# Attention logits of a graph layer as a linear part plus a bend: where each part is computed

## The chip, the cores and the metric

The kernel runs on one core of a Trainium2 chip. A core has five engines that run side by side and wait for each other through semaphores: TensorE (PE, matrix products into PSUM), VectorE (DVE), ScalarE (ACT), GpSimd (POOL) and SyncE (SP, which here only issues DMAs). The metric is the device time of one execution in microseconds (us); the median of three runs of the kernel before is 2187.97 us (2185.05 to 2188.51).

## The reference

A graph attention layer with 6250 nodes, 100,000 edges sorted by dst, 128 features, 8 heads of 16:

```
h  = max(layernorm(x), 0)
hidden = h[src] @ ni_w.T + ni_b + h[dst] @ nj_w.T + nj_b + edge @ e_w.T + e_b   # [E, 128]
hidden = where(hidden >= 0, hidden, 0.2 * hidden)
logit  = einsum('ehd,hd->eh', hidden.reshape(E, 8, 16), attn)                   # [E, 8]
score  = softmax of logit over the edges of one src
msg    = concat(h[dst], edge) @ msg_w.T + msg_b, each head times its score
out    = x + segment_sum(msg, src) @ out_w.T + out_b
```

## The kernel before

It has stages that follow one another, each a function with its own engine programs and a barrier behind it.

- `tables` (to about 145 us): layernorm, the projections of the nodes (`w_node`, three blocks of 128 columns: for src, for dst, for the message), and the tables from which edges are put in order of src. VectorE does most of it in a written order.
- `buckets` (to 205 us): edges are counted by bucket of 128 src nodes; a bucket's edges are later read in units of 256 rows.
- `edges` (to 1250 us; the scatter stage): 196 groups of 512 edges. For each, SyncE loads the edge features and a window of 128 dst rows; TensorE turns the features, multiplies by `w_edge` (L929) and adds the dst part by a one-hot product (L935); ScalarE copies the result to `rows` in SBUF (`to_rows`, L874). A row has two halves: the hidden part (without the src term) and the message, each 128 floats and 4 spare ones; column D of the first holds the src id. VectorE finds each edge's place (`find_place`, L974 to L993) and GpSimd scatters the rows to DRAM by 4 indirect DMAs a group (`scatter`, L824). There are R = 4 buffers of `rows`; `find_place` writes `place` and the id of a group only when the scatter four groups earlier has landed (`scattered`).
- `logits` (to 1746 us): 224 groups of 4 tiles of 128 edges, in order of src. SyncE loads the first half rows (`half`, two DMAs a group, L1036, into W = 8 buffers). GpSimd subtracts the bucket's base from the ids (`node_in_bucket`, L1144). TensorE spreads these ids over the lanes (`spread`, L1088); ScalarE makes the one-hot matrix from them (`distance` L1120, `one_hot` L1126); TensorE multiplies it with the src table, split in three bf16 parts (L1106), and adds the half row by an fp32 product with the identity (L1109; together `hidden`). ScalarE copies the sum from PSUM (L1134), VectorE makes the leaky relu (`leak`, L1174), GpSimd multiplies by attn (`scale`, L1154), VectorE sums each head (`head_sums`, L1180).
- `spread_of_logits`, `maxima` (left out at run time when logits lie close), `sums` (to 2085 us; exp, weighing, sums per node) and `output`.

The order on each engine is written out: `staggered(engine, n, [(lag, step), ...], W)` runs, in slot s, every listed step for group s - lag, in the order of the list. An engine carries out its program strictly in that order; a step that waits holds up all that follows on its engine. TensorE's list in `logits` is `[(0, spread), (2, hidden)]`, ScalarE's `[(0, distance), (1, one_hot), (3, copy_hidden)]`, GpSimd's `[(0, node_in_bucket), (5, scale)]`, VectorE's `[(3, add_half), (4, leak), (6, head_sums)]`, where `add_half` returns at once, since `on_tensor(u)` is true for every group. The sums stand in 4 PSUM banks (`hid_ps`), `spread` uses 4 others. A load into a `half` buffer waits for `summed`, the end of `hidden` eight groups earlier.

Of the kernel before, what the change touches and what calls it, by code (L numbers as in the profile page):

```python
# [41 lines left out]
SLOPE = 0.2  # L42


class Plan:


    def __init__(self, n_nodes, n_edges, dim, heads):
# [18 lines left out]
        self.HALF = dim + 4  # L67
# [33 lines left out]
def gnn_kernel(nc, x, src, dst, edge_attr, w_node, w_edge, w_out, ni_b, nj_b, e_b, msg_b, out_b,  # L101
# [5 lines left out]
    with ExitStack() as whole:  # L107
# [48 lines left out]
        t.attn = sb("attn", [P, D])  # L156
        t.out_bias = sb("out_bias", [P, D])
# [85 lines left out]
def tables(nc, pl, t):  # L243
    D, NT = pl.D, pl.NT
    META = pl.EG // 2
    with ExitStack() as ctx:
# [8 lines left out]
        bias_in = sb("bias_in", [P, 2, D])  # L255
        stats = sb("stats", [P, NT * 6])
# [21 lines left out]
        weights_loaded = sem("weights_loaded")  # L278
        bias_loaded = sem("bias_loaded")
# [21 lines left out]
        with nc.Block() as block:  # L301
# [84 lines left out]
            def _(pe):  # L386
# [10 lines left out]
                pe.wait_ge(weights_loaded, 16 * 5)  # L397
# [16 lines left out]
            def _(dve):  # L414
# [45 lines left out]
                chain.then(nc.vector.memset(bias[:, D:2 * D], 0.0))  # L460
                dve.wait_ge(std_ready, 1)
# [230 lines left out]
def edges(nc, pl, t):  # L692
# [8 lines left out]
    with ExitStack() as ctx:  # L701
# [32 lines left out]
        rows_ready, scattered, placed = map(sems, ("rows_ready", "scattered", "placed"))  # L734
# [29 lines left out]
        with nc.Block() as block:  # L764
# [32 lines left out]
            def _(pool):  # L797
# [20 lines left out]
                def scatter(after, u):  # L818
# [3 lines left out]
                    pool.wait_ge(rows_ready[u], after)  # L822
                    for j in range(J):
# [123 lines left out]
            def _(dve):  # L947
# [24 lines left out]
                def find_place(i, u):  # L972
# [19 lines left out]
                    v.tensor_copy(rows[:, u, D:J * pl.ROW:pl.ROW],  # L992
                                  t.id1[:, ds(col, J)]).then_inc(ids_ready[u], 1)  # L993

# [11 lines left out]
                def program(near):  # L1006
                    if near:
                        staggered(dve, N_IT, [(0, one_hot), (0, split_window), (0, split_rest),
                                              (1, find_place)])
                    else:  # L1010
                        staggered(dve, N_IT, [(1, find_place), (1, add_gathered)])
# [29 lines left out]
def logits(nc, pl, t):  # L1041
# [3 lines left out]
    with ExitStack() as ctx:  # L1045
# [3 lines left out]
        def sems(name):  # L1049
# [6 lines left out]
        hid = sb("hid", [P, W, J * D])  # L1056
        loaded, rel_ready, rel_spread, away_ready, one_t_ready = map(
            sems, ("half_loaded", "rel_ready", "rel_spread", "away_ready", "one_t_ready"))
        summed, evicted, leaky, scaled, logit_ready = map(
            sems, ("hidden_summed", "hidden_evicted", "leaky_ready", "hidden_scaled",  # L1060
                   "logit_ready"))
# [5 lines left out]
        def on_tensor(u):  # L1067
            return u >= 0

        with nc.Block() as block:  # L1070
            @block.sync
            def _(sp):
                rows_of = OfUnits(nc, sp, "row", t.unit_row, pl.E)

                def load(i, u):
                    starts = rows_of.of_group(i, u)
                    wait_used(sp, summed[u] if on_tensor(u) else evicted[u], i)
# [5 lines left out]
            def _(pe):  # L1083
# [29 lines left out]
                staggered(pe, N_IT, [(0, spread), (2, hidden)], W)  # L1113

            @block.scalar
            def _(act):
# [12 lines left out]
                def copy_hidden(i, u):  # L1129
                    if not on_tensor(u):  # L1130
                        return
                    act.wait_ge(summed[u], i + 1)
                    wait_used(act, logit_ready[u], i)
# [509 lines left out]
```

## Time and profile before

| | |
|---|---|
| median of 3 runs | 2187.97 us (2185.05 to 2188.51) |
| profiled execution | 2184.51 us, span 2182.5 us, mean granted TensorE clock 0.947 |
| busy share of the span | PE 81%, PEld (weight loads) 66%, DVE 59%, ACT 42%, POOL 63% |
| scatter stage | first scatter issued at 219.29 us, last at 1240.98 us |
| logits stage | first load at 1249.87 us, last matmul at 1742.7 us |

Times in the profile count from the start of the span. PE is a matmul, PEld a weight load, which runs ahead of and beside matmuls; their ends are modelled. In a timeline each row has the start in us, the duration in us, the engine, the line, the operation, what it writes and reads, how many instructions the row merges, and in brackets how long the engine was idle before and what released it ("issue" is no wait that the profile shows). The clock is given as a share of 2.4 GHz: 1.00 is 2.4 GHz, 0.50 is 1.2 GHz.

### The profile page before, as it was taken

Reading aid. Unit: us, or ns where it says so; the run is one execution under the profiler, and the core shown is the slowest. Engines: PE = TensorE matmul, PEld = TensorE weight load, DVE = VectorE, ACT = ScalarE, POOL = GpSimd, SP = SyncE. Lnnn points to the kernel's source line nnn. Section 1 sums busy time; section 2 is a strip of 40 time slices with the busy share of each in tenths; the row PEclk is TensorE's granted clock in tenths of the full one; section 3 lists DMA queues with packets and bytes.
Section 4 is the critical chain, followed back from the end, with each engine's and each line's share of the span. In section 5 each row is a group of like instructions: output and inputs, shape, how many; then the busy total and the mean of one; then the engine's idle time right before and its main releaser. Section 6 shows DMA issues by size and latency. Waiting matters only on the chain. (4 is left out here: it accounts for less than half of the span.)

```text
span 2182.5 us, 56169 instructions
## 1 busy us (share of the span) xinstructions
PE 1765.9 (81%) x15339; PEld 1432.2 (66%) x15340; DVE 1297.7 (59%) x3298; ACT 906.2 (42%) x1589; POOL 1381.2 (63%) x1698
## 2 busy tenths in 40 slices
PE   0553988888888888888888399999999948888878
PEld 0222766666666666666666299999999837777755
DVE  3984655555555555555555145555555678888832
ACT  0100434343434343433434178888888712222211
POOL 0000777777777777777777567777777737777700
PEclk9986999999999999999999799999999969999955
DMA  3111555555555555555555255555555347777721
GB/s 93 67 53 39 187 179 177 182 179 181 177 183 175 183 176 182 178 183 176 181 178 180 89 140 124 125 126 125 125 124 125 88 121 195 193 195 194 180 71 47
DMA packets 358180, 320.56 MB, mean 147 GB/s; under 512 B 35946, under 2 KB 304556, under 8 KB 358146
## 3 DMA queue, kind: packets, MB, share of 16 engines
q1 hardware_dynamic: 258290, 184.34, 31.7%
q0 software_dynamic: 37632, 105.65, 13.2%
q10 hardware_dynamic: 62224, 30.16, 5.5%
q8 instruction: 15, 0.25, 0.1%
q14 instruction: 19, 0.16, 0.0%
HBM read 204.39 MB, written 116.00 MB: 147 GB/s over the span
## 5 line engine op out<-in xcount | busy, mean ns | idle before, releaser
L824 POOL DMA_INDIRECT sorted_rows<-rows,place x784 | 784.0, 1000 | 248.7 <-issue 185.6
L929 PE MATMUL psum<-w_edge,feat_t 128*128 128x256 f32 x1568 | 478.5, 387 | 0.0
L874 ACT COPY rows<-psum 128x1024 f32<-128x1024 f32 x196 | 198.5, 1013 | 571.1 <-DMA sorted_rows<-rows,place 357.6
L935 PE MATMUL psum<-windows,dst_hot_t 128*128 128x256 bf16 x2352 | 395.8, 276 | 0.0
L1109 PE MATMUL psum<-half,ident 128*128 128x128 f32 x1792 | 392.6, 301 | 0.0
L1154 POOL TENSOR_TENSOR hid<-hid,attn 128x512 f32<-128x512 f32 x224 | 285.2, 1273 | 132.3 <-DVE hid L1174 132.3
L935 PEld LDWEIGHTS psum<-windows,dst_hot_t 128*128 128x128 bf16 x2352 | 227.4, 97 | 128.4 <-issue 1.1
L1467 PE MATMUL psum<-wm,one_s 128*128 128x136 f32 x1792 | 267.5, 293 | 46.5 <-DVE one_s L1484 41.6
L1452 POOL TENSOR_TENSOR wm<-msg,wm 128x512 f32<-128x512 f32 x224 | 235.9, 1058 | 93.4 <-ACT wm L1430 89.9
L1174 DVE SCALAR_TENSOR_TENSOR hid<-psum,hid 128x512 f32<-128x512 f32 x224 | 155.0, 692 | 235.3 <-ACT hid L1134 235.3
L1467 PEld LDWEIGHTS psum<-wm,one_s 128*128 128x128 f32 x1792 | 224.2, 191 | 89.7 <-issue 74.2
L1109 PEld LDWEIGHTS psum<-half,ident 128*128 128x128 f32 x1792 | 271.0, 191 | 0.0
L990 DVE TENSOR_TENSOR place<-place_f,pad_off 128x4 int32<-128x4 f32 x196 | 33.3, 170 | 395.8 <-DMA sorted_rows<-rows,place 395.3
L1106 PE MATMUL psum<-nodes,one_t 128*128 x1792 | 255.3, 220 | 0.0
L929 PEld LDWEIGHTS psum<-w_edge,feat_t 128*128 128x128 f32 x1568 | 236.8, 188 | 10.8
L1120 ACT ACTIVATE away<-psum,less_p 128x512 bf16<-128x512 f32 x224 | 153.9, 687 | 119.9 <-PE psum L1088 119.9
L899 PE MATMUL psum<-ident_bf,dst_hot 128*128 128x128 bf16 x784 | 78.1, 222 | 154.3 <-DVE dst_hot L956 154.1
L1106 PE MATMUL psum<-node_a,one_t 128*128 x896 | 199.1, 222 | 2.3 <-issue 0.2
L899 PEld LDWEIGHTS psum<-ident_bf,dst_hot 128*128 128x128 bf16 x784 | 45.5, 98 | 198.0 <-DVE dst_hot L956 197.7
L1430 ACT ACTIVATE wm<-shared,less_top 128x32 f32 (+1 forms) x224 | 71.9, 321 | 227.8 <-PE psum L1467 226.5
L1126 ACT ACTIVATE one_t<-away,ones 128x512 bf16<-128x512 bf16 x224 | 159.3, 711 | 0.0
L1496 DVE TENSOR_TENSOR nodes<-nodes,psum 128x136 f32 x448 | 131.8, 294 | 40.0 <-PE psum L1467 1.7
(167 smaller groups left out, 2753.6 us busy)
## 6 DMA issues: line engine op xcount, KB each, us to landing
half<-sorted_rows SPq DMA_DIRECT2D x448, 132.0 KB, 2.6
feat<-in_edge_attr SPq DMA_DIRECT2D x195, 256.0 KB
msg<-sorted_rows ACTq DMA_DIRECT2D x224, 128.0 KB, 3.4
msg<-sorted_rows SPq DMA_DIRECT2D x224, 128.0 KB, 3.4
windows<-dst_table SPq DMA_DIRECT2D x196, 128.0 KB, 2.1
sorted_rows<-rows,place POOLq DMA_INDIRECT x784
dst_table<-bm_out SPq DMA_DIRECT2D x50, 128.0 KB, 1.7
out<-xs SPq DMA_DIRECT2D x4, 640.0 KB
```

The costliest lines, as they stand in the source:

```text
L824: nc.gpsimd.indirect_dma_start(out=t.rows[:, :], out_offset=bass.IndirectOffsetOnAxis(ap=place[:, u, j:j + 1], axis=0), in_=rows[:, u, j * ...
L874: nc.scalar.copy(rows_view(u), prod_view(u)).then_inc(rows_ready[u], 1)
L929: last = nc.tensor.matmul(to, feat_t[:, u % 2, j * P:(j + 1) * P], t.w_edge[:, :], start=True, stop=not near)
L935: last = nc.tensor.matmul(to, dst_hot_t[:, u % 2, j * P:(j + 1) * P], part, start=False, stop=k == 2)
L1106: last = nc.tensor.matmul(to, one_t[:, u, j * P:(j + 1) * P], part, start=k == 0, stop=k == 2 and not on_tensor(u))
L1109: last = nc.tensor.matmul(to, t.ident[:, :], half[:, u, j * H2:j * H2 + D], start=False, stop=True)
L1120: nc.scalar.activation(away[:, u % 2, :], rel_ps[u], ACT.Abs, bias=t.less_p[:, :]).then_inc(away_ready[u], 1)
L1126: nc.scalar.activation(one_t[:, u, :], away[:, u % 2, :], ACT.Relu, bias=t.ones[:, 0:1], scale=-1.0).then_inc(one_t_ready[u], 1)
L1154: nc.gpsimd.tensor_tensor(h, h, under(t.attn[:, :], J), ALU.mult).then_inc(scaled[u], 1)
L1174: v.scalar_tensor_tensor(hid[:, u, :], hid_ps[u] if on_tensor(u) else hid[:, u, :], SLOPE, hid[:, u, :], ALU.mult, ALU.max).then_inc(leaky ...
L1452: nc.gpsimd.tensor_tensor(tiles[:, :, 0:D].rearrange("p j (h d) -> p j h d", d=HD), msg[:, u, :].rearrange("p (j h d) -> p j h d", j=J, d=HD),
L1467: last = nc.tensor.matmul(sum_ps[u][:, (j // K) * WM:(j // K + 1) * WM], one[:, u, j * P:(j + 1) * P], wm[:, u % 4, j * WM:(j + 1) * WM], ...
```

## The change

Leaky relu times attn of one number z with weight a is written as u + c max(u, 0) with u = s z. For a > 0, s = 0.2 a and c = 4; for a < 0, s = a and c = -0.8. The scaling by s goes into the weights (`w_node`, `w_edge`, the biases) in `tables`. The part linear in u is summed per head and edge, but only over what `rows` holds (dst and edge), in `edges`. In `logits` the src part with the biases is added as before, hidden is now u, and the sum over a head of c max(u, 0) is added to the stored sum.

(The src term of the linear part is left out: it is the same for all edges of one src and one head, so the softmax over the edges of a src does not depend on it.)

What the code does:

- `tables`: eight VectorE instructions, before the reciprocal of the deviation, make `slope` and `t.bend` (c, in place of attn) and scale the weights; TensorE's first product waits for them (`weights_scaled`).
- A half row is 140 floats (128, 8 sums, 4 spare), before 132; the id stands behind the sums (`pl.ID`).
- `edges`: VectorE's `line` sums each head of a group's first half rows into `rows`, with lag 2, after `rows_ready`; the scatter waits for it.
- `logits`: ScalarE's copy, the leak and GpSimd's scale are gone. `hidden` has lag 3. In every fourth group (u % 4 == 3) the identity product is left out and VectorE adds the half row to the sum, PSUM to PSUM (`add_half`). `bend` is c max(u, 0) from PSUM to SBUF, `head_bends` the sum by head, `add_line` adds the stored sum. A load into a `half` buffer waits for `summed` and for `logit_ready`, which `add_line` sets.

```diff
+RISE = 1.0 / SLOPE - 1.0
+FALL = 1.0 - SLOPE
...
-        self.HALF = dim + 4
+        self.LIN = dim
+        self.ID = dim + heads
+        self.HALF = dim + heads + 4
...
-                pe.wait_ge(weights_loaded, 16 * 5)
+                pe.wait_ge(weights_scaled, 1)
...
+                dve.wait_ge(weights_loaded, 16 * 5)
+                chain.then(nc.vector.scalar_tensor_tensor(slope[:, :], t.attn[:, :], SLOPE, t.attn[:, :],
+                                                          ALU.mult, ALU.min))
+                nc.vector.tensor_tensor(bias[:, 0:D], bias[:, 0:D], slope[:, :], ALU.mult)
+                nc.vector.tensor_tensor(t.w_edge[:, 0:D], t.w_edge[:, 0:D], slope[:, :], ALU.mult)
+                nc.vector.tensor_scalar(fall[:, :], t.attn[:, :], 0.0, FALL, ALU.is_lt, ALU.mult)
+                chain.then(nc.vector.tensor_tensor(
+                    w_node[:, 0:2 * D].rearrange("p (k d) -> p k d", k=2), ..., under(slope[:, :], 2), ALU.mult))
+                chain.then(nc.vector.tensor_scalar(t.bend[:, :], t.attn[:, :], 0.0, RISE, ALU.is_gt, ALU.mult))
+                chain.then(nc.vector.tensor_tensor(t.bend[:, :], t.bend[:, :], fall[:, :], ALU.subtract))
+                nc.vector.tensor_copy(fall[:, 0:1], t.bend[:, 0:1]).then_inc(weights_scaled, 1)
...
# edges
+                    pool.wait_ge(line_ready[u], after)                     # in scatter
...
+                def line(i, u):
+                    dve.wait_ge(rows_ready[u], i + 1)
+                    tiles = rows[:, u, :].rearrange("p (j f) -> p j f", f=pl.ROW)
+                    v.tensor_reduce(tiles[:, :, pl.LIN:pl.LIN + pl.H],
+                                    tiles[:, :, 0:D].rearrange("p j (h d) -> p j h d", d=pl.HD),
+                                    AX.X, ALU.add).then_inc(line_ready[u], 1)
...
-                                              (1, find_place)])
+                                              (1, find_place), (2, line)])
...
# logits
         def on_tensor(u):
-            return u >= 0
+            return u % 4 != 3
...
-                    wait_used(sp, summed[u] if on_tensor(u) else evicted[u], i)
+                    wait_used(sp, summed[u], i)
+                    wait_used(sp, logit_ready[u], i)
...
-                    wait_back(pe, leaky if on_tensor(u) else evicted, i, u, 4)
+                    wait_back(pe, bent_ready, i, u, 4)
...
-                staggered(pe, N_IT, [(0, spread), (2, hidden)], W)
+                staggered(pe, N_IT, [(0, spread), (3, hidden)], W)
...
-                staggered(act, N_IT, [(0, distance), (1, one_hot), (3, copy_hidden)], W)
+                staggered(act, N_IT, [(0, distance), (1, one_hot)], W)
...
-                staggered(pool, N_IT, [(0, node_in_bucket), (5, scale)], W)
+                staggered(pool, N_IT, [(0, node_in_bucket)], W)
...
                     dve.wait_ge(summed[u], i + 1)                           # add_half
+                    tiles = hid_ps[u].rearrange("p (j d) -> p j d", d=D)
+                    v.tensor_tensor(tiles, tiles, half[...][:, :, 0:D], ALU.add).then_inc(half_added[u], 1)
+
+                def bend(i, u):
+                    dve.wait_ge(summed[u] if on_tensor(u) else half_added[u], i + 1)
+                    wait_used(dve, bends_ready[u], i)
+                    v.scalar_tensor_tensor(bent[:, u, :]..., hid_ps[u]..., 0.0, under(t.bend[:, :], J),
+                                           ALU.max, ALU.mult).then_inc(bent_ready[u], 1)
+
+                def head_bends(i, u):
+                    dve.wait_ge(bent_ready[u], i + 1)
                     wait_used(dve, logit_ready[u], i)
+                    v.tensor_reduce(bends[:, u, :], bent[:, u, :]..., AX.X, ALU.add).then_inc(bends_ready[u], 1)
+
+                def add_line(i, u):
+                    dve.wait_ge(bends_ready[u], i + 1)
+                    v.tensor_tensor(t.logits[...], half[...][:, :, pl.LIN:pl.LIN + H], bends[:, u, :]...,
+                                    ALU.add).then_inc(logit_ready[u], 1)
+
+                staggered(dve, N_IT, [(4, add_half), (5, bend), (6, head_bends), (7, add_line)], W)
-                staggered(dve, N_IT, [(3, add_half), (4, leak), (6, head_sums)], W)
```

## Rows read from the trace of the kernel before

**Rows 1.** Stretches: start:end, us, busy us per engine, clock, DMA share, GB/s

```profile
400.00:700.00 300.00, 251.26 (x2251) 195.09 (x2249) 166.14 (x521) 120.63 (x174) 229.58 (x232) 1.00 0.54 180
1400.00:1600.00 200.00, 199.15 (x2222) 185.08 (x2221) 118.66 (x185) 164.12 (x279) 145.85 (x277) 1.00 0.52 125
```

**Rows 2.** Groups by line: busy us, mean ns | idle before, releasers

```profile
L824 POOL DMA_INDIRECT sorted_rows<-rows,place x784 | 784.0, 1000 | 248.7 <-issue 185.6 <-ACT rows L874 49.3 <-DVE rows L992 13.4
...
L990 DVE TENSOR_TENSOR place<-place_f,pad_off 128x4 int32<-128x4 f32 x196 | 33.3, 170 | 395.8 <-DMA sorted_rows<-rows,place 395.3 <-DVE place_f L986 0.2
```

**Rows 3.** Timeline of the logits stage: TensorE's slots and VectorE's pace

```profile
1500.76 0.32 PEld L1088 LDWEIGHTS psum<-ident_bf,rel_bf 128*128 128x128 bf16 x4
...
1501.09 0.69 DVE L1174 SCALAR_TENSOR_TENSOR hid<-psum,hid 128x512 f32<-128x512 f32 x1 [1.05 <-ACT hid L1134]
...
1501.70 0.68 DVE L1180 TENSOR_REDUCE shared<-hid 128x512 f32 x1
...
1502.41 0.30 PEld L1109 LDWEIGHTS psum<-half,ident 128*128 128x128 f32 x2
...
1502.63 0.10 PEld L1106 LDWEIGHTS psum<-node_a,one_t 128*128 128x128 bf16 x1
...
1503.08 0.32 PEld L1088 LDWEIGHTS psum<-ident_bf,rel_bf 128*128 128x128 bf16 x4
...
1503.19 0.39 PE L1088 MATMUL psum<-ident_bf,rel_bf 128*128 128x128 bf16 x4
...
1505.09 0.32 PEld L1088 LDWEIGHTS psum<-ident_bf,rel_bf 128*128 128x128 bf16 x4
```

**Rows 4.** SyncE's own waits: us in total, times, longest us

```profile
SPq L1036 <- PE psum L1109: 77.6, 184, 0.5
```

**Rows 5.** Instructions up to 603.75 us: L824 (GpSimd), then L990 (VectorE)

```profile
0.00:603.75 603.75, 295.15 (x294) 0.95 0.43 138
...
0.00:603.75 603.75, 12.81 (x76) 0.95 0.43 138
```

**Rows 6.** Timeline of the scatter stage: scatters, place writes, a bf16 one-hot

```profile
601.87 0.98 POOL L824 DMA_INDIRECT sorted_rows<-rows,place  x1 [0.30 <-issue]
...
603.81 0.16 DVE L990 TENSOR_TENSOR place<-place_f,pad_off 128x4 int32<-128x4 f32 x1 [2.82 <-DMA sorted_rows<-rows,place]
...
604.08 0.69 DVE L956 TENSOR_TENSOR dst_hot<-dst_rel,lane_bf 128x512 bf16<-128x512 bf16 x1
604.44 1.19 POOL L824 DMA_INDIRECT sorted_rows<-rows,place  x1 [0.30 <-DVE rows L992]
...
608.58 0.16 DVE L990 TENSOR_TENSOR place<-place_f,pad_off 128x4 int32<-128x4 f32 x1 [1.81 <-DMA sorted_rows<-rows,place]
```

**Rows 7.** Timeline of the logits stage's first groups; last row a stretch there

```profile
1249.87 14.28 SPq L1036 DMA_DIRECT2D half<-sorted_rows  x17
...
1253.74 0.34 PEld L1088 LDWEIGHTS psum<-ident_bf,rel_bf 128*128 128x128 bf16 x4 [33.12 <-POOL rel_bf L1144]
1258.44 0.15 PEld L1106 LDWEIGHTS psum<-node_a,one_t 128*128 128x128 bf16 x1
...
1259.30 0.15 PEld L1106 LDWEIGHTS psum<-node_a,one_t 128*128 128x128 bf16 x1
...
1256.00:1262.00 6.00, 4.80 (x32) 4.26 (x32) 0.00 (x0) 2.61 (x5) 1.03 (x6) 0.50 0.64 155
```

**Rows 8.** The tile half: from issue to landing of its DMAs

```profile
DMA to landing us min/median/max: 2.4/2.6/4.1
```

**Rows 9.** Timeline of the first scatter: VectorE's second id write, GpSimd

```profile
219.04 0.17 DVE L992 COPY rows<-id 128x4 f32<-128x4 f32 x1
...
219.29 1.54 POOL L824 DMA_INDIRECT sorted_rows<-rows,place  x1 [9.99 <-ACT rows L874]
```

**Rows 10.** The tables stage: a stretch, and a neighbour of the added instructions

```profile
70.00:120.00 50.00, 27.18 (x92) 11.65 (x93) 50.00 (x111) 8.41 (x31) 0.00 (x0) 1.00 0.23 79
...
63.13 0.34 DVE L467 TENSOR_SCALAR normed<-nodes,mean_x,rstd 128x128 f32<-128x128 f32 x1
```

More of the change, by code:

```diff
@@ L156, in gnn_kernel @@
         t.attn = sb("attn", [P, D])
+        t.bend = t.attn
         t.out_bias = sb("out_bias", [P, D])
@@ L460, in _ @@
                 chain.then(nc.vector.memset(bias[:, D:2 * D], 0.0))
+                dve.wait_ge(weights_loaded, 16 * 5)
[5 more added lines that the diff above has]
+                chain.then(nc.vector.tensor_tensor(
+                    w_node[:, 0:2 * D].rearrange("p (k d) -> p k d", k=2),
+                    w_node[:, 0:2 * D].rearrange("p (k d) -> p k d", k=2),
+                    under(slope[:, :], 2), ALU.mult))
+                chain.then(nc.vector.tensor_scalar(t.bend[:, :], t.attn[:, :], 0.0, RISE, ALU.is_gt, ALU.mult))
+                chain.then(nc.vector.tensor_tensor(t.bend[:, :], t.bend[:, :], fall[:, :],
+                                                   ALU.subtract))
+                nc.vector.tensor_copy(fall[:, 0:1], t.bend[:, 0:1]).then_inc(weights_scaled, 1)
                 dve.wait_ge(std_ready, 1)
@@ L733, in edges @@
                    "ids_ready"))
-        rows_ready, scattered, placed = map(sems, ("rows_ready", "scattered", "placed"))
+        rows_ready, line_ready, scattered, placed = map(
+            sems, ("rows_ready", "line_ready", "scattered", "placed"))
         next_ready = sem("next_row_ready")
@@ L1178, in head_sums @@
-                def head_sums(i, u):
-                    dve.wait_ge(scaled[u], i + 1)
-                    v.tensor_reduce(t.logits[:, ds((i * W + u) * J * H, J * H)],
-                                    hid[:, u, :].rearrange("p (k d) -> p k d", d=HD),
-                                    AX.X, ALU.add).then_inc(logit_ready[u], 1)
-                staggered(dve, N_IT, [(3, add_half), (4, leak), (6, head_sums)], W)
+                    tiles = hid_ps[u].rearrange("p (j d) -> p j d", d=D)
+                    v.tensor_tensor(tiles, tiles,
+                                    half[:, u, :].rearrange("p (j f) -> p j f", f=H2)[:, :, 0:D],
+                                    ALU.add).then_inc(half_added[u], 1)
@@ new lines, in bend @@
+                def bend(i, u):
+                    dve.wait_ge(summed[u] if on_tensor(u) else half_added[u], i + 1)
+                    wait_used(dve, bends_ready[u], i)
+                    v.scalar_tensor_tensor(bent[:, u, :].rearrange("p (j d) -> p j d", d=D),
+                                           hid_ps[u].rearrange("p (j d) -> p j d", d=D),
+                                           0.0, under(t.bend[:, :], J), ALU.max,
+                                           ALU.mult).then_inc(bent_ready[u], 1)
@@ new lines, in head_bends @@
+                def head_bends(i, u):
+                    dve.wait_ge(bent_ready[u], i + 1)
+                    wait_used(dve, logit_ready[u], i)
+                    v.tensor_reduce(bends[:, u, :], bent[:, u, :].rearrange("p (k d) -> p k d", d=HD),
+                                    AX.X, ALU.add).then_inc(bends_ready[u], 1)
+                def add_line(i, u):
+                    dve.wait_ge(bends_ready[u], i + 1)
+                    v.tensor_tensor(
+                        t.logits[:, ds((i * W + u) * J * H, J * H)].rearrange("p (j h) -> p j h", j=J),
+                        half[:, u, :].rearrange("p (j f) -> p j f", f=H2)[:, :, pl.LIN:pl.LIN + H],
+                        bends[:, u, :].rearrange("p (j h) -> p j h", j=J),
+                        ALU.add).then_inc(logit_ready[u], 1)
```

38 lines of the change are left out of this document (11 added, 27 removed).

## The prediction

> **What bounds the kernel now.** I read the busy time by stretch first. Two stretches carry most of the span and the change touches both: the scatter stage (about 217 to 1242 us) and the logits stage (1254 to 1743 us). In the scatter stage GpSimd is the fullest engine, 229.58 of 300 us; in the logits stage TensorE is, 199.15 of 200 us [rows 1].
>
> Scatter: the grouped lines give 784 indirect DMAs of 1.000 us on GpSimd and 248.7 us of idle time, of which 185.6 is "issue" [rows 2]. In the timeline two take 2.57 us (601.87 to 604.44), one 1.28, and 0.30 us lies before each whatever is named as releaser [rows 6]: the engine is issuing all the time, 4 x 1.28 = 5.1 us a group. The buffers are far ahead. By 603.75 us 294 scatters had started and 76 places were written [rows 5], so the place write at 603.81 is that of group 76 and waits for the landing of group 72, while GpSimd is at group 73: rows are ready over ten us before they are scattered.
>
> Logits: the first weight load of a group's spread (L1088) stands at 1500.76, 1503.08 and 1505.09 [rows 3]: 4.33 us for two groups, 2.165 for one. It fits the stage: 224 x 2.165 = 485 us. VectorE needs 0.69 + 0.68 of that (L1174, L1180). SyncE's queue waits for the matmuls that free a half buffer 184 times, at most 0.5 us [rows 4]: loads are issued as soon as hidden of eight groups earlier is done. As spread runs two slots ahead of hidden, load k leaves at the end of slot k-6 and is wanted at slot k, five slots (10.8 us) later. TensorE waits for nothing.
>
> **The change in the logits stage.** Call slot s what TensorE does from one spread to the next: spread(s), then hidden(s-3) (before: s-2). Removed: ScalarE's copy and GpSimd's product with attn; with 164.12 and 145.85 us of 200 [rows 1] neither engine bounds the stage, so nothing is gained by that alone. In one group of four TensorE also loses its identity matmuls: in the timeline the step from the identity's weight load to the next tile's is 0.22 us (1502.41 to 1502.63) [rows 3], 0.9 a group; by the pace of the bf16 loads in the spread (four in 0.28) the slot falls from 2.165 to 0.32 + 12 x 0.07 = 1.2. TensorE alone would need 3 x 2.165 + 1.2 = 7.7 us for four groups in place of 8.66.
>
> VectorE gets four steps, in a written order: in its slot s add_half(s-4) if that is a fourth group, bend(s-5), head_bends(s-6), add_line(s-7). Work for four groups: consecutive 512-column instructions start 0.61 us apart (1501.09, 1501.70) [rows 3], so nine of them take 5.5 us, and four add_lines (128x32; nearest rows 128x4 at 170 ns [rows 2] and 128x512 at 690; I take 0.2, as 32 is nearer to 4) 0.8: 6.3 of 8.66 us. It is not full, but its order counts, because the added wait does: **a load into a half buffer now waits for add_line of eight groups earlier**, the last step of the chain, instead of hidden. SyncE's queue holds nothing but these loads, in order; behind the load, GpSimd's subtraction, the spread and, since TensorE is in order, the hidden of a group that is long ready all wait.
>
> How late is add_line? add_line(4m) stands in one slot with add_half(4m+3), behind it. So it waits for hidden(4m+3), which TensorE does in slot 4m+6. And its load is wanted at the start of slot 4m+8. The loop, from the start of slot 4m+6:
> - spread 0.32 and 12 bf16 matmuls at about 0.07 = 0.85; the last matmul ends 0.2 after its load (spread: loads until 1503.40, end 1503.58) [rows 3]; 0.05 until another engine starts, a guess: 1.42.
> - add_half, bend, head_bends at 0.61, add_line 0.2: 2.03.
> - SyncE's wait ends: 0.05, a guess too.
> - First DMA of a load to spread: at the start of the stage, where nothing else holds it, 1249.87 to 1253.74 [rows 7]: 3.87. In it are the second DMA's later issue, its landing (2.4 to 4.1, median 2.6 [rows 8]) and the subtraction.
> - So slot 4m+8 starts at 7.37 instead of 1.2 + 2.165 = 3.4. Slots 4m+8 and 4m+9 are full, 4.33, and slot 4m+10 closes the loop.
>
> Sum 11.70 us for four groups against 8.66, 3.04 more. Other loops lie just below: a load whose add_line waits for bend two groups on (a full slot 2.165 and 0.25 to its end; bend and head_bends 1.22, add_line 0.2, load 3.92) gives 7.76 us for three slots, and the first loop's 7.37 for two slots with twice the second make 22.89 for eight, 11.45 for four. The stall is therefore not one slow step; shortening add_half by 0.3 would give 11.5. Loads 0 to 7 wait for nothing, so 54 of the 56 rounds pay: 54 x 3.04 = +164. Bounds: landing 2.4 and faster bf16, 11.2, +137; add_half to PSUM, which no row shows, from 0.61 to twice that, and landings 0.8 later, half way to the longest of 4.1, 13.1, +240. I take the middle sum, as its durations are rows of this stage. The wider rows of half (560 for 528 bytes) cost the DMA share nothing: it is 0.52 here and the pace falls [rows 1].
>
> The Trainium skill ("DMA: Bandwidth & Descriptors", Anatomy of one DMA) says that a semaphore wait is served by the issuing sequencer before the DMA is dispatched, and that about 2.0 us of a DMA are fixed, with bytes over 436e3 on top: by it a 143 KB load takes an estimated 2.3 us where the row has 2.6, and the sum would be 54 x 0.3 = 16 us lower. It speaks against the change in the same way: behind the wait nothing of the latency is hidden.
>
> At the stage's start hidden comes one slot later, with fewer matmuls in the first two rounds; at its end the last logits come by four steps on one engine in place of four on three: 0 for both.
>
> **The scatter stage.** Added: VectorE's line, a 512-column sum, by the same form 0.68 us a group [rows 3], and GpSimd's wait for it. VectorE waits about 2 us a group for landings (395.8 us over 196) [rows 2], so 0.68 fits there. line(k) stands behind find_place(k+1), which waits for the landing of scatter k-3: for group 76 behind the place write at 608.58 [rows 6], so done by 609.6, and GpSimd, at group 73 from 601.87, comes to 76 at 601.87 + 3 x 5.1 = 617. Over 7 us to spare. At the very start there is no lead: line(0) comes behind find_place(1), whose last write starts at 219.04, while GpSimd started at 219.29, released by ScalarE's rows [rows 9]; line ends at about 219.9 and the start seems to come 0.9 behind its release: +1.5. Rows of 1120 for 1056 bytes: I assume that GpSimd's time goes by rows, 128 an instruction as before; were it bytes, 6% of 784, +47. One scatter that starts while VectorE makes a bf16 one-hot takes 1.19 for 0.98 us [rows 6]; if line did that in every group, +196 x 0.21 = 41, if never 0. I take 0, as the mean of all 784 is 1.000 although such instructions run in every group.
>
> The Trainium skill ("SBUF — State Buffer", Who interferes with whom) says that on trn2 a tensor_reduce never contends for the port that VectorE shares with GpSimd; by that the 41 would be 0. No row here shows a scatter beside such a wide reduction.
>
> **Weights.** Eight VectorE instructions, four of them waited for, before the reciprocal. By a neighbour of 128x128 (0.34) [rows 10], seven of them and one of a single column: 2.7 us. VectorE is full in this stage (50.00 of 50) [rows 10], so all of it is on the path.
>
> **Sum.** 164 + 1.5 + 2.7 = +168. The profiled execution took 2184.51 (span 2182.5), so 2352 by itself; it lies 3.5 below the median of the runs, and from that, 2187.97 + 168 = **2356 us**.
>
> **Rivals.**
> 1. *The load stays hidden and TensorE's saving is all there is*: 56 x 0.96 = -54, with +4 elsewhere 2138. For: TensorE is the full engine. Against: the loop without the load is 7.8 us, so the load would have to take under 0.9 to keep even 8.66 and under nothing to reach 7.7; the shortest landing is 2.4. It decides on whether add_line(4m) really waits for hidden(4m+3), as I read the order. 9%.
> 2. *The loop, and a slower scatter* (bytes or the port, +47 or +41): 2356 + 45 = 2401. 12%.
> 3. *TensorE's clock falls in the new pauses* (about 2 us, twice in 11.7): at the start of the stage the granted clock is 0.50 (1.2 GHz) and a tile takes 0.86 us (1258.44 to 1259.30) [rows 7] for 0.445, so a slot 4.0 and the loop 16.3: 54 x 7.6 = +410, 2600. Against: at 27.18 us of 50 busy, the clock stays at 1.00 (2.4 GHz) [rows 10]. 5%. The Trainium skill ("TensorE: Matmul & The Clock Gate", Part 1) has the clock follow how busy the engine was lately; the rows at either level agree.
> 4. *The stall and the saving cancel* (the wait does not bind in most rounds): within a few us of 2190. 4%.
>
> **Numbers.** The forecast has 70%. Slower by over 0.2% (4.4 us, about what a measurement can tell): 70 + 12 + 5 + 1 = 88%; faster 9 + 1 = 10%; within, 2%. The loop's bounds give 2329 to 2432; the second loop alone (2.59 a group) would give 2283. Range 2283 to 2425, which leaves out rivals 1, 3 and 4 and the far end of 2.
>
> **What would show it.** The logits stage at 2.9 us a group, some 650 us in all; TensorE waiting for the subtraction (L1144's line) about twice in four groups, 1.8 to 2.4 us each; SyncE's queue waiting for VectorE's add_line, no longer for matmuls; scatters still 1.28 us apart; the clock at 1.00 in both stages. Wrong: spread and hidden without pauses, or loads that land before the spread's turn.

## The result, and the profile after

The changed kernel takes 2461.95 us (median of 4 runs, 2456.22 to 2470.82) against 2187.76 for the one before on the same chip (4 runs, 2185.05 to 2188.51): ratio 1.126, 95% interval [1.122, 1.130]. The forecast was 2356, with a range to 2425. The direction was right, and so was the loop that the added wait makes; the size was 106 us short, and the time lies outside the range.

The profiled execution took 2459.31 us (span 2457.6). By stage, from the first instruction of one to the first of the next:

| stretch | before | after | difference | forecast |
|---|---|---|---|---|
| start to first scatter | 219.29 | 222.94 | +3.7 | +4.2 |
| first to last scatter | 1021.7 | 1047.1 | +25.4 | 0 |
| last scatter to first spread | 12.8 | 13.0 | +0.2 | 0 |
| first spread to the logits' first maximum | 493.9 | 740.0 | +246.1 | +164 |
| from there to the end | 434.8 | 434.6 | -0.2 | 0 |

Two misses, then: 82 us in the logits stage and 25 in the scatter stage.

Stretches of the kernel after, as in [rows 1]: start:end, us, busy us of PE, PEld, DVE, ACT, POOL, clock, DMA share, GB/s. The last four are within one round of four groups.

```profile
400.00:700.00 300.00, 243.00 (x2176) 188.61 (x2175) 188.61 (x557) 116.86 (x168) 232.13 (x223) 1.00 0.57 180
1400.00:1600.00 200.00, 149.88 (x1330) 132.99 (x1329) 90.91 (x196) 77.84 (x120) 20.85 (x120) 0.80 0.36 87
...
1600.00:1602.00 2.00, 2.00 (x27) 1.95 (x25) 1.02 (x3) 1.30 (x2) 0.35 (x2) 1.00 0.00 0
...
1607.00:1607.50 0.50, 0.50 (x6) 0.44 (x5) 0.00 (x0) 0.00 (x0) 0.00 (x0) 0.50 0.59 100
1607.50:1608.50 1.00, 1.00 (x7) 0.94 (x7) 0.00 (x0) 0.00 (x0) 0.00 (x0) 0.50 0.77 204
...
1610.50:1611.00 0.50, 0.50 (x8) 0.49 (x7) 0.00 (x0) 0.47 (x1) 0.03 (x1) 1.00 0.00 0
```

In the logits stage no engine is full any more: TensorE fell from 199.15 to 149.88 of 200 us. What it still shows as busy includes slower work: within the round shown the granted clock is 1.00 (2.4 GHz) at 1602, 0.50 (1.2 GHz) from 1607.0 to 1610.0, and 1.00 again by 1610.5. Other rounds are slow for longer: a mean of 0.80 from 1400 to 1600 is half speed for 40% of that time, and over the stage (1297.5 to 2017.6) the mean is 0.83, half speed for about a third.

Who waits, in the kernel after: first SyncE's queue, answering to [rows 4], then what GpSimd's subtraction waits for and who waits for it (us, times).

```profile
SPq L191 <- DVE shared L1208: 316.9, 151, 6.9
```

```profile
L1170 POOL TENSOR_TENSOR rel_bf<-half,tile_base x224: 197/197/248, 1282.8 to 2010.2; 128x4 bf16<-128x4 f32 x112
its engine sat idle before it (us, times) until:
  DMA half<-sorted_rows: 661.7, 224
...
who waited for it (us, times):
...
  PEld psum L1121: 232.5, 125
```

Where SyncE waited 77.6 us for matmuls, it now waits 316.9 us for VectorE's add_line, up to 6.9 us at a time. GpSimd waits for a landing before every one of the 224 groups, and TensorE for GpSimd 125 times. The load is exposed, as forecast. One round in the timeline (as in [rows 3]; L1188 is add_half, L1195 bend, L1208 add_line, L1170 the subtraction):

```profile
1601.58 0.32 PEld L1121 LDWEIGHTS psum<-ident_bf,rel_bf 128*128 128x128 bf16 x4
...
1602.80 0.70 DVE L1188 TENSOR_TENSOR psum<-psum,half 128x512 f32<-128x512 f32 x1 [1.78 <-PE psum L1139]
...
1604.60 0.18 DVE L1208 TENSOR_TENSOR shared<-half,bends 128x32 f32 x1
...
1605.17 0.23 PEld L1121 LDWEIGHTS psum<-ident_bf,rel_bf 128*128 128x128 bf16 x4 [2.59 <-POOL rel_bf L1170]
...
1605.94 0.23 PE L1139 MATMUL psum<-node_a,one_t 128*128 x1 [0.36 <-issue]
...
1608.25 0.73 PE L1142 MATMUL psum<-half,ident 128*128 128x128 f32 x2
...
1609.02 0.34 PEld L1121 LDWEIGHTS psum<-ident_bf,rel_bf 128*128 128x128 bf16 x4 [0.33 <-POOL rel_bf L1170]
1609.02 0.69 DVE L1195 SCALAR_TENSOR_TENSOR bent<-psum,attn 128x512 f32<-128x512 f32 x1 [2.95 <-PE psum L1142]
...
1610.22 0.20 DVE L1208 TENSOR_TENSOR shared<-half,bends 128x32 f32 x1
...
1611.49 0.32 PEld L1121 LDWEIGHTS psum<-ident_bf,rel_bf 128*128 128x128 bf16 x4
...
1614.19 0.20 POOL L1170 TENSOR_TENSOR rel_bf<-half,tile_base 128x4 bf16<-128x4 f32 x1 [3.67 <-DMA half<-sorted_rows]
...
1614.44 0.23 PEld L1121 LDWEIGHTS psum<-ident_bf,rel_bf 128*128 128x128 bf16 x4 [0.86 <-POOL rel_bf L1170]
```

Read it as two loops. The first is the forecast's: slot 4m+6 starts at 1601.58, add_half at 1602.80 (1.22), add_line ends at 1604.78 (1.98), the load that waited for it lets slot 4m+8 start at 1609.02 (4.24). That is 7.44 us; the forecast had 7.37. (In this round hidden of slot 4m+7 ends there too, at 1608.98.) But the two slots behind it take 2.47 and 2.95 instead of 4.33 together, and the second was not full: it ended in a wait for a subtraction (1614.19). That wait belongs to the second loop, from slot 4m+7 (1605.17): its hidden starts 0.36 us late by "issue", runs largely at half clock (an fp32 pair takes 0.73 us at 1608.25, and 0.44 once the clock is up again), and ends only at 1609.0, 3.85 us after the slot's start. Then bend to add_line's end 1.40, and the load 4.02. The second loop is 9.27 us for three slots where the forecast had 7.76, so the round ends at 12.86 instead of 11.70. Over the stage, from the 56 add_halves (1297.5 to 2017.6), the mean round is 13.09.

The round shown is a little quicker than the mean. Over 46 rounds in the middle of the stage, slots 4m+6 to 4m+8, the first loop, take 7.51 us in the mean, and the two stretches of three slots behind them, the second loop's, 8.70 (to 4m+11) and 10.07 (to 4m+14). That is 26.28 for eight slots, 13.14 for four: the sequence that the prediction names in passing, at 22.89 and 11.45.

Scatter stage after, answering to [rows 2]; then its timeline, answering to [rows 6]:

```profile
L849 POOL DMA_INDIRECT sorted_rows<-rows,place x784 | 809.5, 1033 | 250.9 <-issue 207.2 <-DVE rows L1023 42.2 <-ACT rows L899 1.2
```

```profile
600.21 0.68 DVE L1023 TENSOR_REDUCE rows<-rows 128x32 f32<-128x512 f32 x1
600.80 0.68 DVE L981 TENSOR_TENSOR dst_hot<-dst_rel,lane_bf 128x512 bf16<-128x512 bf16 x1
600.91 1.43 POOL L849 DMA_INDIRECT sorted_rows<-rows,place  x1 [0.30 <-issue]
...
605.21 0.98 POOL L849 DMA_INDIRECT sorted_rows<-rows,place  x1 [0.30 <-issue]
...
605.76 0.68 DVE L1023 TENSOR_REDUCE rows<-rows 128x32 f32<-128x512 f32 x1
606.35 0.68 DVE L981 TENSOR_TENSOR dst_hot<-dst_rel,lane_bf 128x512 bf16<-128x512 bf16 x1
606.50 1.39 POOL L849 DMA_INDIRECT sorted_rows<-rows,place  x1 [0.30 <-DVE rows L1023]
```

The idle time before scatters did not change (248.7, then 250.9); their own time did, 784.0 to 809.5, which is all of the 25.4 us. In most groups one scatter is long: the one that starts while VectorE makes the bf16 one-hot (L981). The new line (L1023) stands just ahead of that one-hot and pushes it onto the scatter's start. Of 768 scatters (the first and last eight left out), 151 start within the one-hot, at 1.21 us in the mean; before, it was 91, at 1.13.

### The profile page after: what moved, and what is told of

It is laid out like the page before. It is cut to its first block and busy times, and to the rows that moved or that the text cites. A ratio compares the mean times of both kernels' runs of the same rounds, so it can differ in the third digit from the quotient of the medians.

```text
span 2457.6 us, 55689 instructions
## 1 busy us (share of the span) xinstructions
PE 1823.4 (74%) x14891; PEld 1463.6 (60%) x14892; DVE 1450.0 (59%) x3782; ACT 800.8 (33%) x1365; POOL 1131.8 (46%) x1474
## 3 DMA queue, kind: packets, MB, share of 16 engines
q0 software_dynamic: 37632, 112.05, 12.8%
## 5 line engine op out<-in xcount | busy, mean ns | idle before, releaser
L849 POOL DMA_INDIRECT sorted_rows<-rows,place x784 | 809.5, 1033 | 250.9 <-issue 207.2
L1142 PE MATMUL psum<-half,ident 128*128 128x128 f32 x1344 | 364.4, 361 | 0.0
L1170 POOL TENSOR_TENSOR rel_bf<-half,tile_base 128x4 bf16<-128x4 f32 x224 | 44.5, 199 | 661.7 <-DMA half<-sorted_rows 661.7
L1195 DVE SCALAR_TENSOR_TENSOR bent<-psum,attn 128x512 f32<-128x512 f32 x224 | 153.8, 686 | 296.8 <-PE psum L1142 296.8
L1139 PE MATMUL psum<-nodes,one_t 128*128 x1792 | 269.6, 242 | 0.0
L1142 PEld LDWEIGHTS psum<-half,ident 128*128 128x128 f32 x1344 | 259.9, 240 | 0.0
L1121 PE MATMUL psum<-ident_bf,rel_bf 128*128 128x128 bf16 x896 | 102.2, 246 | 207.8 <-POOL rel_bf L1170 207.3
L1139 PE MATMUL psum<-node_a,one_t 128*128 x896 | 214.9, 246 | 17.3 <-issue 17.1
L1121 PEld LDWEIGHTS psum<-ident_bf,rel_bf 128*128 128x128 bf16 x896 | 68.7, 110 | 235.4 <-POOL rel_bf L1170 232.5
L1139 PEld LDWEIGHTS psum<-nodes,one_t 128*128 128x128 bf16 x1792 | 165.7, 109 | 21.1
```

The source lines that it names most:

```text
L849: nc.gpsimd.indirect_dma_start(out=t.rows[:, :], out_offset=bass.IndirectOffsetOnAxis(ap=place[:, u, j:j + 1], axis=0), in_=rows[:, u, j * ...
L1121: last = nc.tensor.matmul(rel_ps[u][:, j * P:(j + 1) * P], rel_bf[:, u, j:j + 1].to_broadcast([P, P]), t.ident_bf[:, :], start=True, stop= ...
L1139: last = nc.tensor.matmul(to, one_t[:, u, j * P:(j + 1) * P], part, start=k == 0, stop=k == 2 and not on_tensor(u))
L1142: last = nc.tensor.matmul(to, t.ident[:, :], half[:, u, j * H2:j * H2 + D], start=False, stop=True)
L1195: v.scalar_tensor_tensor(bent[:, u, :].rearrange("p (j d) -> p j d", d=D), hid_ps[u].rearrange("p (j d) -> p j d", d=D), 0.0, under(t.bend ...
```

## The experiments

**1. The wait alone.** The kernel before, with nothing changed but that a load waits for the last step of the group that used its buffer.

```diff
 wait_used(sp, summed[u] if on_tensor(u) else evicted[u], i)
+wait_used(sp, logit_ready[u], i)
```

> The kernel before, with one wait added: a load of half rows also waits for the last VectorE step (head_sums) of eight groups earlier; nothing is computed otherwise. Theory (the added wait closes a loop through the load): head_sums of a group follows the leak two groups on, so spread k+8 comes at the earliest some 7.8 us after spread k+5, 2.6 us a group for 2.165: the logits stage 95 us longer, about 2283 us in all, up to 2330 if TensorE's clock falls in the pauses. Rival (the wait is harmless; the loss lies in VectorE's new work or the PSUM-to-PSUM addition): 2188, no change.

Measured 2282.88 us (2281.85 to 2284.75), ratio 1.043 [1.041, 1.045]; the logits stage is 93.2 us longer. Its waits and its stretch:

```profile
SPq L186 <- DVE shared L1181: 168.4, 214, 5.7
```

```profile
1400.00:1600.00 200.00, 174.61 (x1866) 155.48 (x1864) 100.12 (x156) 137.46 (x234) 122.07 (x234) 1.00 0.44 105
```

One more wait on a queue, with every engine's arithmetic as before, costs 93 us. The loop can be computed from rows (95 us were expected), as long as the clock stays at 1.00, which it does here.

**2. The wait taken away from the change.** GpSimd, which has only its subtraction left, copies the 32 stored sums out of `half` right after its subtraction; a load waits for that copy and for TensorE (or add_half), not for add_line.

```diff
-wait_used(sp, summed[u], i)
-wait_used(sp, logit_ready[u], i)
+wait_used(sp, summed[u] if on_tensor(u) else half_added[u], i)
+wait_used(sp, line_taken[u], i)
...
+nc.gpsimd.tensor_copy(<logits of the group>, <LIN columns of half>).then_inc(line_taken[u], 1)
...
+dve.wait_ge(line_taken[u], i + 1)
+at = t.logits[:, ds((i * W + u) * J * H, J * H)]
+v.tensor_tensor(at, at, bends[:, u, :], ALU.add)           # add_line
```

> The changed kernel, but GpSimd copies the stored head sums out of the half row into the logits right after it subtracts the bucket's base, add_line adds to them there, and a load waits for that copy and for hidden (or add_half) alone, as before the change. Theory (the loop through add_line and the load is the whole loss of the logits stage): TensorE is the bound again at 7.7 to 8.0 us for four groups, the stage about 440 us, the clock at 1.00; in all 2188 - 48 + 28 (scatter stage) = about 2168, between 2150 and 2200. Rival (VectorE's longer chain or the added lag of hidden is at fault): 2400 or more.

Measured 2148.02 us (2144.16 to 2151.72), ratio 0.980 [0.979, 0.982], 20 less than expected and just under the range given. The stage falls from 740.0 to 429.5 us and the round from 13.09 to 7.44. Its stretch:

```profile
1400.00:1600.00 200.00, 194.73 (x2360) 184.12 (x2358) 157.52 (x347) 138.93 (x215) 52.33 (x320) 1.00 0.63 153
```

The clock is 1.00. So all of the loss in this stage hangs on that one wait; the rest of the change gains.

**3. add_half last in VectorE's list**, so that add_line(4m) no longer stands behind add_half(4m+3).

```diff
-[(4, add_half), (5, bend), (6, head_bends), (7, add_line)]
+[(5, bend), (6, head_bends), (7, add_line), (4, add_half)]
```

> The changed kernel with add_half moved to the end of VectorE's slot, behind add_line, so that no add_line waits for the hidden of the group three on. Theory (my first loop sets the period): that loop is gone, the second, over three slots, is left: with the measured 4.1 us from add_line to spread 7.9 to 8.3 us for three slots, 10.6 to 11.1 for four groups in place of 12.94, so about 2355, between 2330 and 2400. Rival (the period is set by the second loop and the fallen clock anyway): within 30 us of 2462.

Measured 2372.34 us, ratio 1.084 [1.082, 1.085]; round 11.53, mean clock 0.90 from 1400 to 1600. The order made the first loop, and without it 90 us come back; the second loop and part of the clock's fall remain.

**4. line ahead of find_place** in VectorE's slot, so that the one-hot doesn't follow it.

```diff
-(1, find_place), (2, line)])
+(2, line), (1, find_place)])
```

> The changed kernel with line ahead of find_place in VectorE's slot of the scatter stage, so that the one-hot comes again right behind the id write. Theory (line pushes the bf16 one-hot 0.6 us later, onto the start of a scatter, which then takes 1.4 us): scatters back from 1033 to about 1000 ns mean, 25 us less, 2437 in all. Rival (the wider rows make each scatter longer): mean stays 1033, 2462.

Measured 2443.15 us (2438.78 to 2456.54), ratio 1.118 [1.115, 1.121]; first to last scatter 1026.7 us, +5.0 to before in place of +25.4. The grouped lines, then the timeline:

```profile
L849 POOL DMA_INDIRECT sorted_rows<-rows,place x784 | 789.1, 1007 | 249.1 <-issue 167.0 <-ACT rows L899 41.1 <-DVE rows L1023 40.6
```

```profile
598.90 0.69 DVE L981 TENSOR_TENSOR dst_hot<-dst_rel,lane_bf 128x512 bf16<-128x512 bf16 x1 [0.45 <-issue]
599.34 1.10 POOL L849 DMA_INDIRECT sorted_rows<-rows,place  x1 [0.30 <-ACT rows L899]
...
600.30 0.68 DVE L1023 TENSOR_REDUCE rows<-rows 128x32 f32<-128x512 f32 x1
600.75 0.98 POOL L849 DMA_INDIRECT sorted_rows<-rows,place  x1 [0.30 <-issue]
```

At least 20 of the 25 us were the place of one instruction (run 6, with the same edit, has 1021.0). A scatter that starts within line itself (600.75) takes 0.98 us; one that starts late in the one-hot, 1.10; one that starts early in it (above), 1.39 to 1.43.

The Trainium skill ("SBUF — State Buffer", Who interferes with whom) says that on trn2 a tensor_reduce never contends for the port that VectorE shares with GpSimd: the 0.98 agrees. It infers that a tensor_tensor doesn't hold up the making of descriptors either, but says too that a VectorE instruction with two inputs in SBUF contends with a GpSimd instruction that reads SBUF. The one-hot's two inputs are in SBUF, and a scatter reads its places from there: the 1.43 agrees with the second. A sum with one input in PSUM fits as well: over both kernels and runs 2 to 6, 8, 9 and 12, a scatter that starts with 0.175 to 0.2 us of the one-hot left takes 0.07 us more, and one that starts with as much left of `rank<-psum,next_row` takes no more (131 of them). No run here shows a scatter whose places lie elsewhere.

**5. The pauses filled**: idle bf16 products into a bank that the next spread overwrites, ahead of the waits in slots 4m+7 and 4m+8, to keep the clock up.

```diff
+wait_back(pe, away_ready, i, u, 4)
+for k in range({3: 20, 0: 12}.get(u % 4, 0)):
+    nc.tensor.matmul(rel_ps[u][...], t.ones_bf[:, :], t.ident_bf[:, :], start=True, stop=True)
 pe.wait_ge(rel_ready[u], i + 1)
-wait_back(pe, away_ready, i, u, 4)
```

> The changed kernel with idle matmuls (128x128 bf16, into the bank that spread then overwrites) ahead of TensorE's wait for the subtraction, in the two slots of four in which it pauses: 20 and 12 of them, 1.4 and 0.9 us at 0.07. Nothing that is computed changes. Theory (the 1.4 us by which the period exceeds my sum are matmuls at 1.2 GHz behind the pauses): the clock goes to about 1.00 and the period from 13.1 to between 11.7 and 12.2, so 54 x 1.1 = 60 us less, about 2400, between 2375 and 2425. Rival (the loads themselves come later than I took, two at a time): the clock rises but the time stays within 15 us of 2462.

Measured 2397.82 us (2396.51 to 2402.95), ratio 1.098 [1.096, 1.100]; the stage is 679.6 us, 60.4 less than in the kernel after; the mean round is 12.00. Its stretch, and one round:

```profile
1400.00:1600.00 200.00, 166.15 (x2027) 149.32 (x2027) 100.69 (x218) 87.64 (x136) 23.28 (x134) 1.00 0.40 96
```

```profile
1602.06 0.23 PEld L1124 LDWEIGHTS psum<-ident_bf,rel_bf 128*128 128x128 bf16 x4 [1.52 <-POOL rel_bf L1173]
...
1602.82 0.10 PEld L1142 LDWEIGHTS psum<-node_a,one_t 128*128 128x128 bf16 x1 [0.54 <-issue]
...
1605.50 0.23 PEld L1124 LDWEIGHTS psum<-ident_bf,rel_bf 128*128 128x128 bf16 x4
...
1607.55 0.32 PEld L1124 LDWEIGHTS psum<-ident_bf,rel_bf 128*128 128x128 bf16 x4
...
1610.30 0.24 PEld L1124 LDWEIGHTS psum<-ident_bf,rel_bf 128*128 128x128 bf16 x4 [0.38 <-issue]
```

Work that computes nothing made the kernel some 60 us faster: with the clock up, the waits are shorter as well, since slot 4m+7 lies on a loop. The 0.54 by "issue" remains: TensorE's program fetches the next two groups' bucket numbers into registers there (run 11 moves that fetch, and such a gap goes), and behind a pause nothing covers it.

The Trainium skill ("TensorE: Matmul & The Clock Gate", HAM oscillation) describes a kernel whose clock falls in every round of waits for a load and rises again: the rows of the kernel after agree for most rounds (some 50 falls in 55 rounds); in the one shown it is 1.00 to 0.50 and back, with TensorE idle from 1602.76 to 1605.17 before the fall.

**6. Copied and early**: the edits of 2 and 4 together.

> The two repairs together: line copied out of the half row by GpSimd, so that loads wait for hidden or add_half alone, and line ahead of find_place. The stages follow one another, so the gains add up: 2148 - 20 = 2128. Rival (the gain of the one is partly the other's): 2148.

Measured 2121.71 us (2119.32 to 2123.11), ratio 0.971 [0.969, 0.973]. The logits stage takes 428.0 us, first to last scatter 1021.0, and the two edits add up.

**7. VectorE takes two half rows of four** instead of one, on top of 6.

```diff
-return u % 4 != 3
+return u % 2 == 0
```

> The same two repairs, and VectorE adds the half row in two of four groups. TensorE falls from 7.44 us (measured with one of four) to about 2 x 2.165 + 2 x 0.95 = 6.3 for four groups, VectorE rises to 10 x 0.61 + 4 x 0.15 = 6.7 to 6.9 and becomes the bound: 56 x 0.6 = 34 us less than the one-of-four version, about 2095. Rival (VectorE's waits for TensorE in its order cost more than that): 2128 or more.

Measured 2121.56 us, ratio 0.971 [0.969, 0.973]: nothing against 6, where 27 us were expected. Neither engine is full, and TensorE waits for the subtraction. Its stretch, then its tiles `rel_bf` and `half`:

```profile
1400.00:1600.00 200.00, 177.38 (x2141) 157.51 (x2138) 175.38 (x376) 139.22 (x216) 53.39 (x321) 1.00 0.62 153
```

```profile
  DMA half<-sorted_rows: 316.0, 224
...
who waited for it (us, times):
...
  PEld psum L1122: 52.5, 50
...
L1068 SPq DMA_DIRECT2D half<-sorted_rows x448: 542/543/1061, 1253.4 to 1670.0; - x150
```

SyncE issues its 448 loads from 1253.4 to 1670.0, 0.93 us apart and without a wait for another engine: 1.86 us a group, 7.5 for four. I took that for the next bound, and tested it in 12.

**8. Wide rows alone**: the kernel before with 140 floats in a half row.

```diff
-self.HALF = dim + 4
+self.HALF = dim + heads + 4
```

> The kernel before with rows of 1120 bytes in place of 1056 and nothing else. Theory (GpSimd's time goes by rows, 128 a scatter, and what rose in the changed kernel is VectorE's order): scatters stay at 1000 ns, 2188. Rival (the wider rows take part in the 25 us of the scatter stage): 1006 to 1030 ns, 2193 to 2213.

Measured 2189.1 us (10 runs), ratio 1.002 [1.001, 1.003]; first to last scatter +4.1 us, mean 1005 ns. So 6% more bytes cost at most 4 of the 25 us, not 47: GpSimd's time goes by rows, nearly. It may be less, as runs 6, 7 and 12, with the same rows, take 1021.0 to 1022.7 from first to last scatter.

**9. VectorE adds none of four**, on top of 6.

```diff
-return u % 4 != 3
+return u >= 0
```

> The version with both repairs (line copied out, line ahead of find_place), and TensorE adds the half row in every group; VectorE adds none. Theory (TensorE bounds the logits stage of the repaired version): 8.6 us for four groups in place of 7.43, 56 x 1.1 = 64 us more than 2122, about 2185. Rival (another engine bounds it, ScalarE or the loads): 2122 to 2140.

Measured 2158.94 us (2157.72 to 2160.94), ratio 0.986 [0.984, 0.987], 26 us less than expected. TensorE is full (200.00 of 200) and yet its group takes 2.01 us, as its rows of spread stand 2.01 apart, where before it was 2.165. The step was in the rows before: 1500.76 to 1503.08 is 2.32, 1503.08 to 1505.09 is 2.01 [rows 3]. Weight loads of spread and the first ones of hidden, at 1501.27 in the kernel before and from 1502.35 on in this run:

```profile
1501.27 0.10 PEld L1106 LDWEIGHTS psum<-node_a,one_t 128*128 128x128 bf16 x1 [0.19 <-issue]
...
1502.35 0.32 PEld L1122 LDWEIGHTS psum<-ident_bf,rel_bf 128*128 128x128 bf16 x4
1502.63 0.10 PEld L1140 LDWEIGHTS psum<-node_a,one_t 128*128 128x128 bf16 x1
...
1504.36 0.32 PEld L1122 LDWEIGHTS psum<-ident_bf,rel_bf 128*128 128x128 bf16 x4
```

Every second hidden started late, where the program fetches registers, and with hidden's lag at 3 none does. 112 times 0.31 is 35 us, and the stage is 33.6 shorter than before. The rows place this gain; the lag by itself was not tried.

**10. add_half last**, on top of 7, if VectorE's order had been the reason for its miss (the edit of 3).

> Both repairs, VectorE adds the half row in two of four groups, and add_half stands behind add_line in VectorE's slot. Theory (with two of four the stage is held by VectorE waiting for hidden ahead of work that is ready): bend and the sums no longer wait behind add_half, 7.0 us for four groups in place of 7.5, about 2095. Rival (TensorE's own pauses, when its sequencer fetches the bucket numbers, hold it): 2115 to 2125.

Measured 2126.57 us, ratio 0.971 [0.970, 0.972]: no gain.

**11. Registers fetched ahead of spread**, on top of 7, if the fetch had been the reason.

```diff
-    buckets_now = bucket_of.of_group(i, u)
+    buckets_now = bucket_of.of_group(i, u, True)
...
-staggered(pe, N_IT, [(0, spread), (3, hidden)], W)
+staggered(pe, N_IT, [(3, bucket_of.fetch), (0, spread), (3, hidden)], W)
```

> Both repairs, VectorE adds the half row in two of four groups, and TensorE's sequencer fetches the bucket numbers for hidden ahead of the spread of the same slot instead of between spread and hidden. Theory (after spread TensorE has nothing queued while the numbers come, 0.37 to 0.54 us in every second group): 112 x 0.45 = 50 us less at most, until VectorE's 6.9 us for four groups binds: about 2085. Rival (VectorE's order holds the stage): 2115 to 2125.

Measured 2125.61 us, ratio 0.971 [0.969, 0.972]: no gain, though the fetch did go. TensorE's idle time by "issue" before hidden's first product was 37.2 us in 7 and is 0.0 here, while its weight loads wait for the subtraction 93.4 us (128 times) where they waited 52.5. A gap that goes on an engine that waits for loads turns into a longer wait for loads.

**12. Two queues**: on top of 7, ScalarE's queue issues the second of a group's two loads.

```diff
-load_units(t, sp, starts, range(Q), u, half, 0, H2, loaded)
+load_units(t, sp, starts, range(1), u, half, 0, H2, loaded)
...
-staggered(act, N_IT, [(0, distance), (1, one_hot)], W)
+staggered(act, N_IT, [(0, load_second), (3, distance), (4, one_hot)], W)
```

> The copied line, line early, VectorE adding two half rows of four (as in the kernel that gained nothing by it), and the second of a group's two loads issued by ScalarE's queue, about four slots ahead of its use, in place of SyncE's. If SyncE's own pace of issuing two loads a group (1.91 us a group) is what held that kernel at 2121 us, the stage now goes by VectorE: two add_half of 0.70, four bend and four head_bends of 0.61, four add_line of 0.18, 7.0 us for four groups in place of 7.64, 56 x 0.64 = 36 us less: 2086 us (2075 to 2105). If the pace is set elsewhere (the path of the transfers, or GpSimd's steps), the time stays at 2121 (2112 to 2135), and TensorE goes on waiting for the subtraction.

Measured 2060.8 us (2060.45 to 2061.6), ratio 0.942 [0.941, 0.944]: the fastest here. Its stretch and its loads:

```profile
1400.00:1600.00 200.00, 199.11 (x2515) 184.79 (x2514) 200.00 (x440) 162.85 (x252) 63.69 (x378) 1.00 0.69 180
```

```profile
L1068 SPq DMA_DIRECT2D half<-sorted_rows x224: 560/561/715, 1253.0 to 1607.5; - x112
```

TensorE and VectorE are full, a group takes 1.59 us (354.5 / 223), and the path carries 180 GB/s where it carried 153. What SyncE alone could issue was the bound of 6, 7, 10 and 11: in each, its 448 loads follow each other 0.93 us apart. The gain is larger than expected (2086) because VectorE's 512-column instructions follow each other 0.60 us apart and add_line adds 0.10: 6.4 us for four groups, not 7.0. Whether the limit of one queue is SyncE's own instructions or its queue behind them is not told apart.

The Trainium skill ("DMA: Bandwidth & Descriptors", Issuing engines are not separate DMA queues) says that a second issuing engine saves only the sequencer's time to issue, usually small beside the transfer. The runs agree that something of the issue is saved, though not whether it is the sequencer's time; it was not small here, 61 us of 2122.

## Why the prediction was right or wrong, point by point

- **The added wait makes a loop over eight buffers.** Right. Run 1 has it from the wait alone (+93.2 us), run 2 removes it from the change (-310 us in the stage).
- **The first loop, 7.37 us to slot 4m+8.** Right: 7.44, but the sum is closer than its terms, by luck: they were 1.42, 2.03 and 3.92 (0.05 and 3.87); the rows have 1.22, 1.98 and 4.24.
- **"Slots 4m+8 and 4m+9 are full, 4.33, and slot 4m+10 closes the loop."** This step failed. They took 5.42 in the round shown, because the second loop, which the forecast put at 7.76 and so nearly out of play, is 9.27. The term that was too small is its "full slot 2.165 and 0.25 to its end", 2.42, taken at full clock and without the fetch: it measured 3.85 (1605.17 to 1609.02), while the steps of VectorE (1.40 for 1.42) and the load (4.02 for 3.92) were nearly right. Run 5 splits it: with the clock up the loop is 8.24 (1602.06 to 1610.30), the term 2.88, and the mean round 12.00. So of the 82 us that were missing, the clock's fall makes 60 (740.0 - 679.6). The other 22 are left at full clock: a round of 12.00 against 11.70 is 55 times 0.30 or 17 us, in which the fetch behind the pause has its part, and about 5 us lie at the ends of the stage, which I have not separated.
- **Rival 3, the clock falls in the pauses, 5%.** It happened, in part. I argued against it with a stage in which TensorE is 54% busy at 1.00 [rows 10]; that is an average, and says nothing of pauses of 2.4 us. Its price, +410, took every slot at half clock; in fact the clock was low for about a third of the stage, and cost 60. A rival that can happen partly belongs in the range, not beside it: the forecast's 2356 with these 60 is 2416.
- **The scatter stage at 0.** This term failed too, by 25.4. The row that told it stood in the prediction, the 1.19 for 0.98 of [rows 6], with a price of 41 for "line in every group". I looked at line itself, and line is harmless (0.98 in run 4). What it did was to move its neighbour, the one-hot, onto a scatter's start, in most groups, which costs as much as 0.45 there. The wider rows cost at most 4, not 47.
- **Weights, +2.7, and line(0), +1.5.** 2.0: from 57.13 to 59.11, the start of the reciprocal. The first scatter then starts 1.72 behind the second id write (221.22) where it was 0.25, so line(0) takes 1.5. Two tenths are left, and the first scatter's start differs by more than that between profiles of the same code (219.29 before, 221.57 in run 1).
- **Copy, leak and scale gone: no gain by that alone.** In the kernel after, yes. In run 9, 33.6 us are gained where hidden's lag is 3, which I priced at 0; in the kernel after the loop covers them.
- **The landing**, 2.6 before [rows 8], is 2.7 after. The estimate of 2.3 from the Trainium skill ("DMA: Bandwidth & Descriptors", Anatomy of one DMA), whose fit is for DMAs that GpSimd issues, is too low for these loads of SyncE.

## What to carry to other kernels

A ring of buffers is paid for by its last reader: before a wait is added to a queue that prefetches, walk from the load round to the load, through every engine's written order, and copy the few numbers that a late reader needs so that the buffer comes free early. Where such a loop opens pauses on TensorE, price the pause twice, once as time and once as the lower clock that the rows show behind such pauses, for each slot that it reaches. And when shortening an engine's work gains nothing, look at who issues the loads before looking at the engines.

## What the runs showed of the hardware

- TensorE's granted clock fell to 0.50 for about a third of the logits stage (mean 0.83), in the round shown after 2.4 us of idleness, though the engine was 75% busy from 1400 to 1600 by the profile; 60 us in all.
- A fetch of registers in TensorE's program costs nothing that shows while it runs ahead (0.0 us by "issue" in run 11), and 0.3 to 0.54 us where nothing covers it (0.31 a slot in the kernel before, 0.36 and 0.54 by "issue" in the rounds shown).
- An indirect scatter of 128 rows takes 0.98 us, 1.10 to 1.43 in the rows shown when it starts while VectorE makes a 128x512 bf16 one-hot from two inputs in SBUF, and 0.98 beside a tensor_reduce of the same size. Over the same ten runs as in 4, what is added is some 0.11 us less than what is left of the one-hot: 0.28 with 0.4 left, 0.49 with 0.6 left.
- One queue issued a 140 KB load every 0.93 us; two queues brought the same stage from 153 to 180 GB/s.
